# A four-layer graph network on one core: messages of the first layer made by source and scattered by destination

## The diff under test

The raw edges are scattered once, in the order of sources. A row now has 53 words: destination, place in the order by destination, the 16 harmonics (made beside this scatter), and the attributes. Both rankings run ahead of it. A new stage runs over the tiles by source: it turns a one-hot of the local source, multiplies it with the block of h (this replaces the gather), turns the result, multiplies it with W in four row tiles, multiplies by the harmonics, adds up, and scatters rows of 66 words (the message, source, local destination, 32 attributes) by destination. The harmonic layer then reads whole rows, sums and makes the hidden values, with no gather. The fine ranks are a stage of their own after it, in another form (counting by one-hot sums in 16 bits).

```diff
+S_DST, S_SLO, S_TO, S_Y, S_SRC, S_DLO, S_A32 = 0, 1, 2, 3, 19, 20, 21
+ROW_S = S_A32 + D
+M_MSG, M_SRC, M_DLO, M_A32 = 0, 32, 33, 34
+ROW_D = M_A32 + D
...
-                    place_edges(k)
-                    sort_edges(k, a, 1)
-                sort_edges(k, a, 0)
+                    for s in range(2):
+                        place_edges(k, s)
+                sort_edges(k, a)
...
+            message_layer(k)
             harmonic_layer(k)
+            fine_ranks(k)
```

The loops of the new stage, a chunk c being four tiles (U = 4, Q = 4 buffers):

```diff
+        @block.gpsimd
+            def turn(i):
+                for q in range(Q):
+                    c = i * Q + q
+                    pool.wait_ge(msg_made, c + 3)
+                    pool.wait_ge(passed, c + (Q + 1))
+                    for u in range(U):
+                        g.indirect_dma_start(k.edges[1], bass.IndirectOffsetOnAxis(ap=to[q][:, u:u + 1], axis=0),
+                                             sent_row[q][:, u, :], None).then_inc(k.moved[q], 16)
...
+        @block.scalar
+            def mark(i, q):
+                act.wait_ge(turned, c + 1)
+                for u in range(U):
+                    last = a_.activation(hot[h][:, u, :], k.iota[:, :], ACT.Abs, bias=row[q][:, u, S_SLO:S_SLO + 1], scale=-1.0)
+                one_hot_of(k, hot[h]).then_inc(made, 1)
+            def turn(i, opening=False, last=False):
+                for q in range(Q):
+                    flatten(i, q)
+                    hold(i, q)
+                    if not (last and q == Q - 1):
+                        mark(*((i, q + 1) if q < Q - 1 else (i + 1, 0)))
+                    keep(i, q)
+                    copy_on(i, q, opening)
...
+        @block.tensor
+            def gather(i, q):
+                pe.wait_ge(flat, c + 3)
+                for u in range(U):
+                    last = t_.matmul(near_ps[:, h * P + u * D:h * P + (u + 1) * D], cold[h][:, u * P:(u + 1) * P],
+                                     k.H[:, bass.ds(at[u], 1), :].rearrange("p a f -> p (a f)"), start=True, stop=True)
+            def lay(i, q):
+                pe.wait_ge(held, c + 3)
+                t_.transpose(flat_ps[:, h * P:(h + 1) * P], near_h[h][:, :], k.ident[:, :]).then_inc(laid, 1)
+            def multiply(i, q):
+                pe.wait_ge(kept, c + 3)
+                pe.wait_ge(multiplied, c + Q)
+                for u in range(U):
+                    last = t_.matmul(message_ps[:, u, :], flat_h[h][u * D:(u + 1) * D, :], k.w0[u * D:(u + 1) * D, :],
+                                     start=True, stop=True, tile_position=(u * D, 0))
+            def turn(i, opening=False, last=False):
+                for q in range(Q):
+                    gather(i, q)
+                    lay(i, q)
+                    if not (last and q == Q - 1):
+                        turn_over(*((i, q + 1) if q < Q - 1 else (i + 1, 0)))
+                    multiply(i, q)
...
+        @block.vector
+                    for u in range(U):
+                        last = v.tensor_tensor(product[h][:, u, :].rearrange("p (o j) -> p o j", j=NY),
+                                               message_ps[:, u, :].rearrange("p (o j) -> p o j", j=NY),
+                                               row[q][:, u, S_Y:S_Y + NY].unsqueeze(1).to_broadcast([P, D, NY]), ALU.mult)
+                    v.tensor_reduce(sent_row[q][:, :, M_MSG:M_MSG + D],
+                                    product[h][:, :, :].rearrange("p u (o j) -> p u o j", j=NY), AXX, ALU.add).then_inc(msg_made, 1)
```

```diff
-                    one_hot_away(k, s, c, hot[q], near)
-                    one_hot_of(k, hot[q]).then_inc(made, 1)
...
-                    last = nc.tensor.matmul(sums[:, bass.ds(at[u] * D, D)], hot[q][:, u, :], msg[q][:, u, :],
+                    last = nc.tensor.matmul(sums[:, bass.ds(at[u] * D, D)], hot[q][:, u, :], row[q][:, u, M_MSG:M_MSG + D],
                                             start=False, stop=True, skip_group_check=True)
...
-            gather_all(k, pool, s, multiplied, copied, passed, started, index, k.harm_table, got, landed, base)
...
+                        last = v.tensor_scalar(hot[q][:, u, :], k.iota[:, :], row[q][:, u, M_DLO:M_DLO + 1], None, ALU.is_equal)
```

More of the change, by code:

```diff
@@ L192, in _ @@
             load(lin_rows[:, :], a["L3_gnn_lin0_w"])
-            load(w0_rows[:, :, :], a["L0_gnn_W"].rearrange("(i j) o -> i j o", i=D))
+            for j in range(NEAR):
+                load(w0_rows[j * D:(j + 1) * D, :, :], a["L0_gnn_W"].rearrange("(i j) o -> i j o", i=D))
             load(gru_b[:, 0, :], spread(a["L3_gnn_gru_bih"]))
@@ L224, in _ @@
             step = Steps(pool, pad_made)
-            step(nc.gpsimd.memset(pad[:, :, :], 0.0))
-            step(nc.gpsimd.memset(pad[:, :, W_SLO:W_DLO + 1], -1.0))
+            for pad in k.pad:
+                step(nc.gpsimd.memset(pad[:, :, :], 0.0))
+            for pad, low in ((k.pad[0], S_SLO), (k.pad[0], S_DLO), (k.pad[1], M_DLO)):
+                step(nc.gpsimd.memset(pad[:, :, low:low + 1], -1.0))
+            step(nc.gpsimd.memset(k.pad[0][:, :, S_TO:S_TO + 1], float(1 << 20)))
             step(nc.gpsimd.memset(k.zeros[:, :], 0.0))
@@ L256, in _ @@
             step(v.memset(k.X[:, k.NB - 1, :], 0.0))
+            step(v.memset(k.attr3[:, k.TC, :], 0.0))
             v.memset(k.rgru[:, :], 0.0).then_inc(x_cleared, 1)
@@ L286, in _ @@
                 step(v.tensor_copy(k.lin[j * D:(j + 1) * D, j, :], tp[0:D, 3, 0:D]))
[L290 to L304, removed]
@@ L307, in place_key @@
[L307 to L355, removed]
@@ L405, in place_edges @@
         of_tile, of_tile_i = sb("of_tile", [P, k.BC]), sb("of_tile_i", [P, k.BC], I32)
-        ps = [ctx.enter_context(nc.psum_tensor(f"p1_ps{h}", [P, 2048], F32)) for h in range(2)]
+        ps = [ctx.enter_context(nc.psum_tensor(f"p{s}_ps{h}", [P, 2048], F32)) for h in range(2)]
         numbered, table, tabled, steps = sem("numbered"), sem("table"), sem("tabled"), sem("steps")
@@ L435, in _ @@
                           ACT.Copy, scale=float(P)).then_inc(picked, 1)
[L436 to L440, removed]
+            if opening:
+                for n in range(2):
+                    pad = k.pad[n]
+                    width = pad.shape[1] * pad.shape[2]
+                    view = k.edges[n][0:P * k.NT, :].rearrange("(p c t) w -> p c (t w)", p=P, c=k.TURNS)
+                    for c in k.pad_pieces:
+                        here = [P, c.stop - c.start, width]
+                        act.dma_start(view[:, c, :], pad[:, :, :].rearrange("p t w -> p (t w)").unsqueeze(1).to_broadcast(here)
+                                      ).then_inc(k.padded[n], 16)
+            else:
+                for n in range(2):
+                    act.wait_ge(k.padded[n], len(k.pad_pieces) * 16)
         @block.tensor
@@ L470, in _ @@
             dve.wait_ge(k.raw_in, 64)
[L471 to L474, removed]
+            v.tensor_scalar(high[0][:, :], keys[:, s, :], 7, None, ALU.logical_shift_right).then_inc(parted, 1)
+            if opening:
+                for h in range(2):
+                    v.tensor_scalar(low[h][:, :], keys[:, h, :], P - 1, None, ALU.bitwise_and).then_inc(parted, 1)
             step(v.tensor_copy(above[:, :], k.below[:, :]))
@@ L558, in refine_tiles @@
     f.PIECE = NT // f.PIECES
-    assert f.PIECE * f.PIECES == NT and f.PIECE * TAIL == 2 * NT
+    assert f.PIECE * f.PIECES == NT and f.PIECE * TAIL == 2 * NT and NW <= NT
     sb = lambda n, sh, d=F32: ctx.enter_context(nc.sbuf_tensor(f"f_{n}", sh, d))
-    slot = max(NT, NW)
-    big = sb("big", [P, 6 * slot])
-    f.C = NT // Q // Q
-    f.rows = [big[:, h * f.C * ROW:(h + 1) * f.C * ROW].rearrange("p (t w) -> p t w", w=ROW) for h in range(2)]
-    f.kind, f.keep, f.of_block, f.mask0, f.mask1, f.along = (big[:, n * slot:n * slot + NT] for n in range(6))
@@ L566, in refine_tiles @@
-    f.mask = [f.mask0, f.mask1]
-    f.low, f.padding, f.tmp = f.along, f.mask1, f.mask0
-    f.laid = [big[:, n * slot:n * slot + NW] for n in range(2)]
-    f.junk = big[:, 5 * slot:5 * slot + NW]
-    f.tail = [big[:, 2 * n * NT:2 * (n + 1) * NT].rearrange("p (t w) -> p t w", w=TAIL) for n in range(3)]
+    big = sb("big", [P, 6 * NT])
+    part = [big[:, n * NT:(n + 1) * NT] for n in range(6)]
+    f.low, f.padding, f.tmp, f.kind = part[0:4]
+    f.running, f.counts = part[0], part[4]
+    f.base_i, f.piece_i = part[1].bitcast(I32), [part[n].bitcast(I32) for n in (2, 3)]
@@ new lines, in refine_tiles @@
+    f.laid, f.junk = [part[n][:, 0:NW] for n in range(2)], part[5][:, 0:NW]
+    f.tail = [big[:, 2 * n * NT:2 * (n + 1) * NT].rearrange("p (t w) -> p t w", w=TAIL) for n in range(3)]
+    more = sb("more_masks", [P, 2, NT], F16)
+    f.mask = [part[5].bitcast(F16)[:, h * NT:(h + 1) * NT] for h in range(2)] + [more[:, h, :] for h in range(2)]
+    f.kind16, f.pieces = sb("kind16", [P, NT], F16), sb("pieces", [P, NT], F16)
+    f.select = sb("select", [P, f.KINDS, P], F16)
```

(188 more changed lines are left out.)

630 lines of the change are left out of this document (313 added, 317 removed).

## The computation

```python
edge_index = jnp.stack([src, dst])
h = jnp.maximum(_layernorm(x, axis=-1), 0.0)
# first layer
Y = real_sh_l3(edge_attr_3)                      # [200000, 16]: harmonics of the edge's direction
msg = h[src][:, :, None] * Y[:, None, :]         # [200000, 32, 16]
agg = jax.ops.segment_sum(msg, dst, num_segments=6250)
x = x + agg.reshape(6250, -1) @ L0_gnn_W + L0_gnn_b
...
# the last layer first makes, for every edge, eh = relu(edge_attr_32 @ en1_w.T + en1_b)
```

## The kernel as it stood

| | us |
|---|---|
| median of 3 runs | 27032.79 (27028.3 to 27040.1) |
| span of the profiled execution | 27016.7 |
| setup and the ranking by destination, until the first scatter is issued | 248.1 |
| scatters by destination, issued | 248.1 to 2240.5 |
| scatters by source, issued | 2262.5 to 4362.3 |
| harmonic layer, gathers issued | 4370.0 to 6431.2 |

### One profiled run, no edit

How to read it: one execution, slowest core, us unless ns; L and a number is a source line. 1 busy time by engine, 2 the same in 40 slices (tenths; PEclk the granted TensorE clock), 3 DMA queues, 4 the chain that set the end, 5 groups by cost and what they waited for, 6 DMA issues and landing times. The chain is left out here.

```text
span 27016.7 us, 549134 instructions
## 1 busy us (share of the span) xinstructions
PE 16906.0 (63%) x127292; PEld 13968.8 (52%) x127293; DVE 13508.5 (50%) x35393; ACT 10260.7 (38%) x24590; POOL 20113.6 (74%) x21456
## 2 busy tenths in 40 slices
PE   1010624997777776443333777778777777777777
PEld 0000304775223775333333677677677677677677
DVE  8201324997998554222222455455455455455455
ACT  0000003664333554333333444444444444444444
POOL 4777777776777777777776777777777777777777
PEclk6555655556999676555555899899899899899999
DMA  3113125998112443112112222222222222222222
GB/s 126 29 48 95 29 37 159 278 278 168 29 29 48 126 126 99 26 26 26 26 26 24 71 69 66 68 69 66 68 69 66 69 69 66 68 69 65 69 69 64
DMA packets 3125050, 2080.52 MB, mean 77 GB/s; under 512 B 2037123, under 2 KB 2626405, under 8 KB 3116551
## 3 DMA queue, kind: packets, MB, share of 16 engines
q1 hardware_dynamic: 1897112, 1022.30, 15.7%
q0 software_dynamic: 736448, 837.95, 12.7%
q10 hardware_dynamic: 489904, 206.24, 3.0%
HBM read 1645.41 MB, written 419.35 MB: 76 GB/s over the span
## 5 line engine op out<-in xcount | busy, mean ns | idle before, releaser
L2349 POOL DMA_INDIRECT e_got<-round_table,e_ring x9384 | 8963.5, 955 | 3009.9 <-issue 2819.9
L2598 DVE SCALAR_TENSOR_TENSOR e_spread<-e_ring,e_nodes,e_got 128x128 f32 x18816 | 5569.6, 352 | 5603.8 <-SPq L2315 2569.7
L2480 PE MATMUL e_outer_ps<-e_ring,e_spread 128*128 x37632 | 5706.4, 299 | 2709.9 <-DVE e_spread L2598 2615.7
L2480 PEld LDWEIGHTS e_outer_ps<-e_ring,e_spread 128*128 128x128 f32 x37632 | 5025.8, 208 | 3273.0 <-issue 3271.1
L2382 ACT ACTIVATE e_outer<-e_outer_ps 128x516 f32<-128x516 f32 x4704 | 2824.0, 600 | 6473.7 <-PE e_outer_ps L2480 6408.7
L1140 POOL DMA_INDIRECT g_got<-second_table,g_index x3232 | 3083.3, 954 | 931.3 <-issue 740.3
L2143 PE MATMUL g_sums<-g_load,g_hot 128*128 128x64 f32 x6464 | 1567.0, 424 | 2504.1 <-DVEq L2182 2482.5
L2491 PE MATMUL e_turn_ps<-ident,e_outer 128*128 128x128 f32 x18816 | 3036.5, 287 | 0.0
L2393 ACT ACTIVATE e_turned<-e_turn_ps 128x512 f32<-128x512 f32 x4704 | 2787.6, 593 | 71.7 <-PE e_turn_ps L2491 60.6
L2143 PEld LDWEIGHTS g_sums<-g_load,g_hot 128*128 128x128 f32 x6464 | 1438.7, 327 | 2631.6 <-issue 2597.4
L2491 PEld LDWEIGHTS e_turn_ps<-ident,e_outer 128*128 128x128 f32 x18816 | 2407.5, 151 | 0.4
(11 more groups left out here) (430 smaller groups left out, 23362.0 us busy)
## 6 DMA issues: line engine op xcount, KB each, us to landing
e_ring<-edges_by_node SPq DMA_DIRECT2D x2346, 272.0 KB
e_got<-round_table,e_ring POOLq DMA_INDIRECT x9384
edge_hidden<-h_hidden ACTq DMA_DIRECT2D x404, 256.0 KB, 4.0
a_inner<-edge_hidden SPq DMA_DIRECT2D x404, 256.0 KB
g_got<-second_table,g_index POOLq DMA_INDIRECT x3232
edges_by_dst<-pad ACTq DMA_DIRECT2D x16, 2020.0 KB, 35.7
edges_by_src<-pad ACTq DMA_DIRECT2D x16, 2020.0 KB, 50.7
f_big<-edges_by_dst SPq DMA_DIRECT2D x16, 2020.0 KB
```

The source lines that it names most:

```text
L2349: g_.indirect_dma_start(got[:, u, :], None, k.round_table, bass.IndirectOffsetOnAxis(ap=index, axis=0)).then_inc(landed[q], 16)
L2480: last = t_.matmul(outer_ps[:, to:to + FULL], spread[n % 4][:, x, :], ring[:, bass.ds(at[x], 1), 0:FULL].rearrange("p a f -> p (a f)"), st ...
L2598: last = v.scalar_tensor_tensor(spread[n % 4][:, x, :].rearrange("p (j i) -> p j i", j=NEAR), ends.unsqueeze(2).to_broadcast(wide), nodes[ ...
```

## A guess before measuring

The message stage, a TensorE-ScalarE loop, was to decide: 448 rankings, 2,010 scatter, 3,350 messages, 1,940 sums, 350 fine ranks made 8,098 against 6,440 us, or 28,690 us; 28,500 was taken, range 27,100 to 29,700 us.

## On the chip

Slower: a run takes 3.5% more time than it did.

The changed kernel takes 27,971.5 us (median of 4 runs) against 27,031.3 us before: a ratio of 1.0347 (95% interval 1.0335 to 1.036), or 940 us slower. The stages after the first layer cost what they cost before.

What follows compares the result with a forecast made beforehand.

Steps and rivals of the forecast that it cites:

- The message stage: New stage by source: TensorE and ScalarE alternate every four tiles, about 8.3 us a chunk, 3,350 us in all.
- Removed, one raw scatter: Scatter of raw edges by destination, 248 to 2,241 us, drops out; a scatter takes some 2,000 to 2,100 us.
- Removed, the gathers: 2 KB gathers leave the first layer's sums; TensorE already busy 655.6 of 700 us at clock 0.50, so little saved.
- the opening statement: Up to 6,440 us, GpSimd's indirect transfers pace three of four stages, two scatters and one gather, 2,000 to 2,100 us apiece.
- The sums stage: First layer's sums without gathers: TensorE's work stays, so 1,940 us, hardly less than 2,070.
- The four products side by side in their row tiles: Message stage: four 32-row products overlap, making a chunk about 8.3 us; one product of 512 columns took 2.07 us.
- The fork in which they run one after another: Message stage: the four products run in sequence, a chunk over 14 us, the time past 30,000 us; no separate chance given.
- Second ranking 200 us: Setup before the first scatter: an added second ranking pass costs about 200 us.
- fine ranks 350 us: Fine ranks, no longer hidden, as a stage of their own: estimated 350 us in the new form.
- The way to the other side: TensorE at full clock: messages about 2,350 us, sums 1,150, kernel near 26,900 us; faster 0.15 overall.

## Afterwards

### Why the prediction held, and where its terms were off

The forecast was slower, 28,500 us with a range of 27,100 to 29,700 and a chance of 0.83; the kernel took 27,971.5 us, 940 us more than before instead of about 1,470. The direction and the mechanism were right, and the size was too large in one term above all.

The main cause: the change put a message stage in place of a scatter, and in it TensorE and ScalarE hand each other every chunk of four tiles in turn. ScalarE copied the gathered rows before it made the next masks, and TensorE stood 1.35 us per chunk until they came. A chunk took 6.88 us and the stage 2,779 us, although GpSimd's scatters alone need about 5.1 us per chunk (four times 0.97 us and 0.30 of gap). With those masks made ahead of the copy, and nothing else changed, the stage took 2,097 us and the kernel 27,269.7 us, which is 682 of the 940 us; the granted clock of the stage rose with it from 0.59 to 0.66, and what that alone gave is not separated. The message stage then cost as much as the scatter that it replaced (2,127 us), and the 258 us that are left are in the main the second ranking (250 us) and the fine ranks (290 us), less the 232 us that the sums stage gave back. That it gave back so little is the second cause: the sums stage, which is the old gather stage without its gathers, kept TensorE's work and its half clock, 1,838 us after and 2,070 before. One wide matmul more per chunk of that stage (128 rows, 128 columns of weights, 512 columns, its result overwritten) raised the granted clock from 0.50 to 1.00 and took 441 us off the kernel. With both edits it took 26,825.9 us, 185 us less than the kernel before.

Point by point:

- Removed, one raw scatter: said to be some 2,000 to 2,100 us, as GpSimd issues one indirect transfer per tile at about 1.3 us. Right: two scatters of 2,014 and 2,108 us became one of 1,995 us, though rows grew from 40 to 53 words and VectorE made the harmonics beside it.
- Removed, the gathers: the step was that they hide behind TensorE, busy 94% at clock 0.50, so that little falls out. Right, and shown on the kernel before: with its gathers alone left out it took 26,870 us, 142 us less. What did not hold is the opening statement that GpSimd paces this stage too: without a single gather it still took 1,940 us. The sums stage was put at 1,940 us and took 1,838; VectorE, which had shared the stage with TensorE at 92%, now worked 23% of it, and TensorE ran without a gap, 4.51 us per chunk.
- The message stage: put at 8.3 us per chunk and 3,350 us, measured 6.88 us and 2,779 us. This is the term that was mis-sized, by 571 of the 698 us between the 1,658 us that were added up and the 960 us that the stages show; the sums stage (102), the fine ranks (60) and the scatter (15) were put too high as well, the second ranking 50 too low. Its parts: gather 1.8 put, 680/404 = 1.68 measured; copy and masks 0.4 + 1.54 + 0.6 put one after another, 0.37 + 0.47 + 1.35 = 2.19 us measured between the gather and the turning of the masks; turning the masks 1.4 put, 404.1/404 = 1.00 measured; products 2.07 put, 844.6/404 = 2.09 measured. The parts put down add to 7.8 us; for the other 0.5 us of the 8.3 no source was given, and the trace has no room for it. The clock was 0.59 and not 0.50, which shortened the gather and the turning: a chunk at the half clock throughout took 7.17 us.
- The four products side by side in their row tiles: right. With one of the four the engine still took 2.07 us for them. The fork in which they run one after another, over 14 us a chunk and past 30,000 us, did not come.
- Second ranking 200 us, fine ranks 350 us: measured 250 us, and 406 us from the sums to the attention maxima, where the kernel before had 116, so 290 us for the fine ranks. They were expected to be no longer hidden, and that was so.
- The way to the other side, TensorE at the full clock in both stages: it did not come by itself. In the sums stage the clock never left 0.50. With one wide matmul more per chunk it was granted in full there, and a chunk took 3.39 us, that matmul included. In the message stage no run was granted more than 0.66.

What the prediction did not see is that most of the loop's waiting could be taken out by an order of calls. It counted ScalarE's masks in the loop and took them for a price of the design.

### What to carry to other kernels

When a gather or a transfer is traded for work on other engines, read first who sets the pace of the stage it leaves: here removing the gathers alone took 142 us off a kernel whose gather stage took 2,070 us. In a stage where two engines pass a chunk back and forth, write down which pieces do not depend on the chunk in hand and put them ahead of the first wait; here one such piece of 1.9 us, placed after a wait instead of before it, cost 682 us, the lower clock of the waiting stage included. And where TensorE is busy all the time at a granted clock of 0.50, look at the clock before the work: here one matmul more per chunk was cheaper than none.

### What was not expected of the hardware

- More work made a stage faster. The sums stage ran 1,815 us with TensorE busy in every microsecond and the granted clock at 0.50 (1.2 GHz). With one full matmul of 512 columns per chunk beside the same small ones, it ran at 1.00 (2.4 GHz), and a chunk went from 4.52 to 3.39 us. The Trainium skill (TensorE: Matmul & The Clock Gate, Part 1: The HAM clock gate) says that the gate goes by how busy TensorE has been, idle at half and busy at full. By the profile's busy share this case does not agree: 1,815 of 1,815 us busy and half the clock. So a full row of busy tenths is no sign that the clock is high; the PEclk row has to be read. What in the added matmul raised the clock was not separated further.
- The Trainium skill (TensorE: Matmul & The Clock Gate, Part 4: PE-mode transpose) says that a transpose does not count as busy in the same way as other work of TensorE. Four of them stand in each chunk of the sums stage, 1.04 of 4.52 us. The same four stood in the chunk that was granted 1.00 with a wide matmul beside them, and no run here takes them out, so their part in the low clock stays open.
- Less work made a stage slower. With three of four row-tiled products left out the message stage went from 0.59 to 0.50 in clock and from 2,779 to 2,912 us, although the three had cost only 0.02 us a chunk. Why the clock fell is not shown.
- Four row-tiled products of 32 rows and 512 columns in f32 took 2.09 us at the half clock, a lone one 2.07 us.
